# A decoder layer on one core: the first batch's projections, scores and product with v as plain f32 products

## What was changed

For the first batch alone, the products of q, k and v, of the context's projection, of the scores and of the probabilities with v are single f32 products on the raw operands, in place of three fp32r products. Their operands leave PSUM in one copy, by ScalarE (q, v transposed, two tiles of probabilities) or VectorE (k, two tiles), and need no low part; the loaded x and context of the first batch are not split. The plain tiles lie in buffers that are used later: transposed x in c_xn, transposed context in b_xn, q and k in upT, v in downT, the transposed probabilities in the x slots of batches 2 and 3, so that x/2 is loaded and two ternary weights are written only behind their last reader. The split of the weights W and q, k, v remains, and is first needed by the second batch. W.r moves to another PSUM bank and waits for the centred weights. x/0 transposed is loaded by SyncE's queue, and not by ScalarE's; the first loads stand in a new order. All five lists are new from the first to the last entry; their beginnings are shown.

```diff
-A_FRONT = """YP0/0 YP1/0 Q/0 K/0 V/0 VT/0 S0/0 S1/0 S2/0 S3/0 P0/0 P1/0 Q/1 K/1 P2/0 P3/0 V/1 YP0/1 VT/1 S0/1
+A_FRONT = """Q/0 K/0 V/0 VT/0 S0/0 YP0/0 S1/0 YP1/0 S2/0 S3/0 Q/1 P0/0 K/1 P1/0 V/1 P2/0 P3/0 YP0/1 VT/1 S0/1
-FRONT_BANKS = ["e", "b0", "a0", "a1", "g", "u", "d", "a0", "a1", "e", "g", "u", "d"]
+FRONT_BANKS = ["a0", "a1", "g", "e", "b0"]
+FRONT_TURN = ["u", "d", "a0", "a1", "e", "g", "u", "d", "a0", "a1", "g"]
...
+ACT_WHOLE = [("Q", 0), ("VT", 0), ("P0", 0), ("P2", 0)]
+DVE_WHOLE = [("K", 0), ("P1", 0), ("P3", 0)]
...
 PE_ORDER = """
-    W.colsum/0 E.YP0/0 E.YP1/0 A.Q/0 A.K/0 A.V/0 W.r/0 A.VT/0 A.S0/0 A.S1/0 A.S2/0 A.S3/0 A.P0/0 A.P1/0 A.Q/1
-    A.K/1 A.P2/0 A.P3/0 A.V/1 E.YP0/1 A.VT/1 A.S0/1 A.S1/1 A.H/0 A.S2/1 A.P0/1 E.YP1/1 A.Y0/0 A.Y1/0 A.S3/1
+    W.colsum/0 A.Q/0 A.K/0 E.YP0/0 A.V/0 W.r/0 E.YP1/0 A.VT/0 A.S0/0 A.S1/0 A.S2/0 A.S3/0 A.Q/1 A.P0/0 A.K/1
+    A.P1/0 A.V/1 A.P2/0 E.YP0/1 A.P3/0 A.VT/1 A.S0/1 A.S1/1 A.H/0 A.S2/1 A.P0/1 E.YP1/1 A.Y0/0 A.Y1/0 A.S3/1
...
 ACT_ORDER = """
-    W.cT0/0 A.xT0/0 A.xT1/0 W.cT1/0 W.hi/0 W.qkv/0 E.YP0/0 W.rh/0 A.Q/0 F.sum0/0 E.YP1/0 F.sum1/0 W.r/0 A.K/0
+    W.qkv/0 W.hi/0 A.Q/0 A.xT0/1 W.rh/0 W.wo/0 A.xT1/1 E.YP0/0 E.ctxT/1 W.r/0 E.YP1/0 A.VT/0 F.sum0/0 F.sum1/0
...
 DVE_ORDER = """
-    W.cT0/0 A.xT0/0 A.xT1/0 W.cT1/0 W.lo/0 W.centre/0 A.bn0/0 A.bn1/0 A.ag0/0 W.split/0 A.ag1/0 A.bn0/1 A.bn1/1
+    A.bn0/0 W.centre/0 A.ag0/0 A.bn1/0 W.split/0 A.ag1/0 W.lo/0 W.wo0/0 A.K/0 W.rs0/0 W.rl/0 A.bn0/1 W.rs1/0
...
+        xT_first = c_xn[:, :, :].rearrange("p t d -> p (t d)").rearrange("p (c s) -> p c s", c=DC)
+        ctxT_first = b_xn[:, :, :].rearrange("p t d -> p (t d)").rearrange("p (c s) -> p c s", c=DC)
+        qk_first = upT[:, :, :].rearrange("p c f -> p (c f)").bitcast(F32)
+        q_first, k_first = qk_first[:, 0:S], qk_first[:, S:2 * S]
+        v_first = downT[:, :, :].rearrange("p c d -> p (c d)").bitcast(F32)[:, 0:S]
+        pT_first = x_all[:, 2:4, :, :].rearrange("p a t d -> p (a t d)").rearrange("p (k q) -> p k q", k=T)
...
+                if n == 2:
+                    sp.wait_ge(a_filled, a_rank("H", 0))
...
+                if n == 0 and step[0] == "P":
+                    t = int(step[1])
+                    act.activation(pT_first[:, :, t * P:(t + 1) * P], src[:, :].rearrange("p (k q) -> p k q", k=T),
+                                   ACT.Copy).then_inc(a_his, 1)
+                elif n == 0 and step == "Q":
+                    act.activation(q_first.rearrange("d (t p) -> d t p", t=T), src[:, :].rearrange("d (p t) -> d t p", t=T),
+                                   ACT.Copy, scale=SCALE).then_inc(a_his, 1)
+                elif n == 0 and step == "VT":
+                    act.activation(v_first, src[:, :], ACT.Copy).then_inc(a_his, 1)
...
+                if j > 0:
+                    act.wait_ge(a_filled, a_rank(("S3", "H")[j - 1], 0))
...
+            def project_first(dst, step):
+                w = "QKV".index(step)
+                if step == "Q":
+                    pe.wait_ge(qkv_centred, 1)
+                for c in range(DC):
+                    if step == "Q":
+                        pe.wait_ge(xT0_loaded[c], 16)
+                    mm = pe.matmul(dst[:, :], wqkv_raw[:, c, w, :], xT_first[:, c, :], start=c == 0, stop=c == DC - 1)
+                return mm
...
-                    mm = product3(dst[:, :], q_hi[:, cols], q_lo[:, cols], k_hi[:, :], k_lo[:, :], True, True)
+                    if n == 0:
+                        mm = pe.matmul(dst[:, :], q_first[:, cols], k_first, start=True, stop=True)
+                    else:
+                        mm = product3(dst[:, :], q_hi[:, cols], q_lo[:, cols], k_hi[:, :], k_lo[:, :], True, True)
...
+                        if n == 0:
+                            mm = pe.matmul(dst[:, :], v_first[:, kc * DH:(kc + 1) * DH], pT_first[:, kc, :], start=kc == 0, stop=kc == T - 1)
+                            continue
...
+                    if n == 0:
+                        if c == 0:
+                            pe.wait_ge(ctxT0_loaded[k], 16)
+                        mm = pe.matmul(dst[:, :], W_raw[:, k * D + c * P:k * D + (c + 1) * P], ctxT_first[:, k, :], start=k == 0, stop=k == DC - 1)
+                        continue
...
-            def ctxT0_rest(c):
-                dve.wait_ge(ctxT0_his, c + 1)
-                dve.tensor_tensor(ctxT_lo[:, c, :], ctxT_raw[:, c, :], f32(ctxT_hi[:, c, :]), ALU.subtract).then_inc(ctxT0_split, 1)
-
-            def xT0_rest(c):
-                dve.wait_ge(xT_his, c + 1)
-                dve.tensor_tensor(a_xT_lo[:, c, :], a_xT_raw[:, c, :], f32(a_xT_hi[:, c, :]), ALU.subtract).then_inc(xT0_split, 1)
...
+                if step == "K" and n == 0:
+                    dve.wait_ge(a_filled, a_rank(step, n))
+                    dve.tensor_copy(k_first, src[:, :]).then_inc(a_los, 1)
+                elif step[0] == "P" and n == 0:
+                    dve.wait_ge(a_filled, a_rank(step, n))
+                    dve.tensor_copy(pT_first[:, :, int(step[1]) * P:(int(step[1]) + 1) * P],
+                                    src[:, :].rearrange("p (k q) -> p k q", k=T)).then_inc(a_los, 1)
```

More of the change, by code:

```diff
@@ L44, in a_tables @@
     later = A_NEXT.split() + [f"{step}/{n}" for n in range(2, 8) for step in A_STEPS.split()]
-    cycle = FRONT_BANKS[2:]
-    use = list(zip(front, FRONT_BANKS[:2] + [cycle[i % len(cycle)] for i in range(len(front) - 2)]))
+    use = list(zip(front, itertools.chain(FRONT_BANKS, itertools.cycle(FRONT_TURN))))
     turn = itertools.cycle(NEXT_BANKS)
@@ L63 @@
 A_LO = ["Q", "K", "VT", "P0", "P1", "P2", "P3", "H"]
-A_LO_PLACE = {key: i for i, key in enumerate(key for key in A_PLACE if key[0] in A_LO)}
+ACT_WHOLE = [("Q", 0), ("VT", 0), ("P0", 0), ("P2", 0)]
+DVE_WHOLE = [("K", 0), ("P1", 0), ("P3", 0)]
+A_HI_PLACE = {key: i for i, key in enumerate(key for key in A_PLACE if key[0] in A_LO and key not in DVE_WHOLE)}
+A_LO_PLACE = {key: i for i, key in enumerate(key for key in A_PLACE if key[0] in A_LO and key not in ACT_WHOLE)}
 B_LO = ["XT0", "XT1", "P0", "P1", "P2", "P3"]
@@ L84 @@
[L84 to L93, removed]
@@ new lines @@
+    A.P1/0 A.V/1 A.P2/0 E.YP0/1 A.P3/0 A.VT/1 A.S0/1 A.S1/1 A.H/0 A.S2/1 A.P0/1 E.YP1/1 A.Y0/0 A.Y1/0 A.S3/1
+    A.P1/1 F.total/0 A.P2/1 E.YP0/2 A.P3/1 A.H/1 B.XT0/0 B.XT1/0 E.YP1/2 A.Y0/1 A.Y1/1 B.XP0/0 A.Q/2 B.XP1/0
+    A.K/2 A.V/2 E.YP0/3 B.S0/0 B.S1/0 A.VT/2 A.S0/2 B.P0/0 B.S2/0 A.S1/2 B.P1/0 B.O0/0 A.P0/2 A.S2/2 B.S3/0
+    B.P2/0 A.P1/2 A.S3/2 B.O1/0 E.YP1/3 B.P3/0 A.P2/2 A.P3/2 B.O2/0 B.O3/0 B.XT0/1 A.H/2 B.XT1/1 E.YP0/4 A.Y0/2
+    A.Y1/2 B.XP0/1 C.g0/0 B.XP1/1 C.u0/0 A.Q/3 C.g1/0 C.u1/0 A.K/3 B.S0/1 C.g2/0 A.V/3 B.S1/1 C.u2/0 C.g3/0
@@ new lines @@
+    B.P0/1 B.S2/1 C.u3/0 A.VT/3 A.S0/3 B.P1/1 C.g4/0 C.u4/0 B.O0/1 B.S3/1 C.g5/0 B.P2/1 C.u5/0 A.S1/3 B.O1/1
+    A.P0/3 C.g6/0 B.P3/1 B.O2/1 C.u6/0 A.S2/3 A.P1/3 B.O3/1 A.S3/3 C.DN0/0 B.XT0/2 A.P2/3 B.XT1/2 C.g7/0 C.u7/0
+    C.DN1/0 E.YP1/4 A.P3/3 B.XP0/2 B.XP1/2 C.g0/1 C.u0/1 A.H/3 C.u1/1 C.g1/1 B.S0/2 C.DN2/0 A.Y0/3 B.S1/2 B.P0/2
+    A.Y1/3 C.DN3/0 C.u2/1 C.g2/1 B.S2/2 C.u3/1 B.P1/2 C.g3/1 B.O0/2 B.S3/2 C.g4/1 B.P2/2 C.u4/1 B.O1/2 C.u5/1
+    A.Q/4 C.g5/1 A.K/4 B.P3/2 B.O2/2 C.g6/1 A.V/4 B.O3/2 C.g7/1 C.DN0/1 B.XT0/3 B.XT1/3 C.u6/1 A.VT/4 A.S0/4
@@ new lines @@
+    E.YP0/5 B.XP0/3 C.u7/1 B.XP1/3 A.S1/4 A.P0/4 C.DN1/1 C.u0/2 C.g0/2 A.S2/4 C.u1/2 C.DN2/1 B.S0/3 C.g1/2
+    C.u2/2 B.S1/3 A.P1/4 B.P0/3 A.S3/4 B.S2/3 A.P2/4 C.g2/2 B.P1/3 B.O0/3 C.DN3/1 C.g3/2 A.P3/4 B.S3/3 B.P2/3
+    C.u3/2 A.H/4 C.g4/2 B.O1/3 C.u4/2 A.Y0/4 A.Y1/4 B.P3/3 C.g5/2 A.Q/5 B.O2/3 C.u5/2 A.K/5 C.g6/2 C.u6/2 A.V/5
+    B.O3/3 C.g7/2 B.XT0/4 B.XT1/4 C.DN0/2 A.VT/5 A.S0/5 C.u7/2 B.XP0/4 B.XP1/4 A.S1/5 C.g0/3 A.P0/5 C.u0/3
+    A.S2/5 C.DN1/2 C.g1/3 E.YP1/5 C.u1/3 B.S0/4 C.g2/3 B.S1/4 A.P1/5 C.u2/3 A.S3/5 B.P0/4 B.S2/4 C.DN2/2 B.P1/4
@@ new lines @@
+    A.P2/5 B.O0/4 C.u3/3 B.S3/4 B.P2/4 C.DN3/2 C.g3/3 A.P3/5 B.O1/4 C.g4/3 C.u4/3 A.H/5 C.u5/3 C.g5/3 B.P3/4
+    B.O2/4 A.Y0/5 C.g6/3 C.u6/3 A.Y1/5 C.DN0/3 C.u7/3 A.Q/6 A.K/6 B.O3/4 A.V/6 C.g7/3 C.DN1/3 B.XT0/5 B.XT1/5
+    A.VT/6 A.S0/6 C.g0/4 C.u0/4 B.XP0/5 A.S1/6 B.XP1/5 A.P0/6 A.S2/6 C.g1/4 E.YP0/6 C.u1/4 C.DN2/3 A.P1/6 A.S3/6
+    C.u2/4 C.g2/4 B.S0/5 B.S1/5 C.g3/4 A.P2/6 C.u3/4 C.DN3/3 A.P3/6 B.P0/5 B.S2/5 E.YP1/6 A.H/6 B.P1/5 B.O0/5
+    C.g4/4 A.Y0/6 A.Y1/6 B.S3/5 B.P2/5 C.g5/4 A.Q/7 B.O1/5 A.K/7 B.P3/5 B.O2/5 C.u4/4 B.O3/5 A.V/7 C.u5/4
@@ new lines @@
+    B.XT0/6 B.XT1/6 C.g6/4 C.u6/4 A.VT/7 A.S0/7 B.XP0/6 B.XP1/6 A.S1/7 C.u7/4 A.P0/7 C.g7/4 A.S2/7 E.YP0/7
+    A.P1/7 A.S3/7 B.S0/6 B.S1/6 A.P2/7 A.P3/7 C.u0/5 C.g0/5 B.P0/6 B.S2/6 A.H/7 C.g1/5 B.P1/6 B.O0/6 A.Y0/7
+    B.S3/6 C.u1/5 C.g2/5 B.P2/6 A.Y1/7 B.O1/6 C.u2/5 C.g3/5 B.P3/6 C.DN0/4 C.u3/5 E.YP1/7 C.g4/5 C.u4/5 B.O2/6
+    B.O3/6 C.g5/5 C.DN1/4 B.XT0/7 B.XT1/7 C.u5/5 C.DN2/4 C.g6/5 C.u6/5 B.XP0/7 B.XP1/7 C.DN3/4 C.g7/5 C.u7/5
+    C.DN0/5 C.u0/6 C.g0/6 C.g1/6 B.S0/7 C.u1/6 B.S1/7 C.DN1/5 B.P0/7 C.g2/6 B.S2/7 C.g3/6 C.u2/6 C.u3/6 B.P1/7
@@ new lines @@
```

(91 more changed lines are left out.)

243 lines of the change are left out of this document (67 added, 176 removed).

## The computation

```python
def _L0_attn_ref(x, head_dim_mask, w_q, w_k, w_v, w_o):
    q = jnp.einsum('bsh,hd->bsd', x, w_q)
    k = jnp.einsum('bsh,hd->bsd', x, w_k)
    v = jnp.einsum('bsh,hd->bsd', x, w_v)
    scores = jnp.einsum('bqd,bkd->bqk', q, k) * scale
    A = jax.nn.softmax(scores, axis=-1)
    h = jnp.einsum('bqk,bkd->bqd', A, v) * head_dim_mask
    return jnp.einsum('bsd,dh->bsh', h, w_o)

def _L0_xattn_ref(x, y, y_mask, W, b):
    x_proj = jax.nn.relu(jnp.einsum('bih,oh->bio', x, W) + b)
    y_proj = jax.nn.relu(jnp.einsum('bjh,oh->bjo', y, W) + b)
    scores = jnp.where(y_mask[:, None, :], -jnp.inf, jnp.einsum('bih,bjh->bij', x_proj, y_proj))
    return jnp.einsum('bij,bjh->bih', jax.nn.softmax(scores, axis=-1), y)

x = x + _L0_attn_ref(_layernorm(x), ...)
x = x + _L0_xattn_ref(_layernorm(x), ctx_1024, mask, W, b)
x = x + _L0_ffn_ref(_layernorm(x), w_gate, w_up, w_down)
```

## Baseline

| what | value |
|---|---|
| time, median of 3 runs | 382.35 us (381.49 to 382.92) |
| profiled execution, its own time | 382.19 us |
| its span in the trace | 380.2 us |
| TensorE busy (PE) | 364.1 us, 96% |
| VectorE (DVE), ScalarE (ACT), GpSimd (POOL) busy | 319.8, 320.0, 294.2 us |
| chain that ended last, share of PE | 79% |
| PE busy in the slices from 0 to 10, 10 to 20 and 20 to 30 us | 7.97, 7.77, 8.96 us |

### Profiler output for the unedited kernel

One profiled execution on the slowest core, in us unless ns is written; L12 is line 12 of the kernel. 1 busy time (PEld: TensorE's weight loads), 2 busy tenths in 40 slices (PEclk: granted clock), 3 DMA queues, 4 the chain that ended last, 5 costly groups with the idle time before them and its releaser, 6 DMA issues.

```text
span 380.2 us, 7393 instructions
## 1 busy us (share of the span) xinstructions
PE 364.1 (96%) x2113; PEld 284.7 (75%) x2142; DVE 319.8 (84%) x921; ACT 320.0 (84%) x598; POOL 294.2 (77%) x425
## 2 busy tenths in 40 slices
...
DMA packets 48167, 36.92 MB, mean 97 GB/s; under 512 B 39552, under 2 KB 41216, under 8 KB 47744
## 3 DMA queue, kind: packets, MB, share of 16 engines
...
## 4 chain that ended last, share of the span: by engine, by line
PE 79%; ACT 7%; DVE 5%; DMA 4%; issue 3%; POOL 1%; ACTq 0%; DVEq 0%; POOLq 0%; SPq 0%
PE b_bank L1047 9%; PE b_bank L1049 9%; PE b_bank L1048 9%; PE d_bank L1251 7%; PE a_bank L1047 6%; PE a_bank L1049 6%; PE a_bank L1048 6%; PE g_bank L1235 5%; PE u_bank L1235 5%; PE b_bank L1163 3%; PE a_bank L1093 3%; DMA a_xT_raw<-in_x_t 2%; PE e_bank L1047 1%; PE e_bank L1049 1%; PE e_bank L1048 1%
## 5 line engine op out<-in xcount | busy, mean ns | idle before, releaser
L674 POOL TENSOR_TENSOR c_work<-c_work 128x512 f32<-128x512 f32 x48 | 61.8, 1290 | 18.1 <-DVE c_work L1491 16.1
L716 POOL TENSOR_SCALAR c_work<-c_work,h_q 128x1024 f32<-128x1024 f32 x31 | 34.9, 1125 | 11.5 <-DVE h_q L1511 11.5
L1504 DVE TENSOR_REDUCE h_max<-c_work 128x1 f32<-128x1024 f32 x32 | 38.8, 1213 | 4.2 <-POOL c_work L674 3.6
L935 ACT ACTIVATE c_work<-g_bank,c_tanh_scale 128x512 f32<-128x512 f32 x52 | 36.0, 692 | 6.4 <-PE g_bank L1235 4.9
L1047 PE MATMUL b_bank<-ctx_hi,b_pT_hi 128*128 128x256 f32 x128 | 38.6, 302 | 0.0
L1491 DVE SCALAR_TENSOR_TENSOR c_work<-c_work,g_bank 128x512 f32<-128x512 f32 x52 | 35.3, 679 | 2.1 <-ACT c_work L935 1.8
L1049 PE MATMUL b_bank<-ctx_hi,b_pT_lo 128*128 128x256 f32 x128 | 36.1, 282 | 0.0
L1048 PE MATMUL b_bank<-ctx_lo,b_pT_hi 128*128 128x256 f32 x128 | 36.1, 282 | 0.0
L1251 PE MATMUL d_bank<-downT,c_half 128*128 128x256 bf16 x256 | 33.3, 273 | 1.5 <-ACT a_xT_raw L962 0.9
L945 ACT ACTIVATE c_half<-c_work 128x1024 bf16<-128x1024 f32 x28 | 29.7, 1066 | 4.1 <-POOL c_work L716 4.1
L1235 PE MATMUL g_bank<-gateT,xqT 128*128 128x512 bf16 x98 | 30.5, 381 | 1.5 <-ACT xqT L908 0.5
...
## 6 DMA issues: line engine op xcount, KB each, us to landing
...
```

Of the source, the lines that this page charges most:

```text
L674: pool.tensor_tensor(h[:, t % 2, half * HALF:(half + 1) * HALF], th[:, j % 2, :], up[:, j % 2, :], ALU.mult).then_inc(hs, 1)
L716: pool.tensor_scalar(h[:, t % 2, :], h[:, t % 2, :], h_q[:, t:t + 1], ROUND if n < LAST else ROUND_F16, ALU.mult, ALU.add).then_inc(h_roun ...
L935: act.activation(th[:, j % 2, :], gu_bank("g", j, n), ACT.Tanh, scale=c_tanh_scale[:, j // 2:j // 2 + 1]).then_inc(tanhs, 1)
L1504: dve.tensor_reduce(h_max[:, one], h[:, t % 2, :], AX.X, ALU.max, apply_absolute_value=True).then_inc(h_maxes, 1)
```

## Timing with the edit

Change in run time: -0.39%.

The changed kernel takes 379.99 us (median of 7, 379.88 to 380.70) beside 381.71 us (380.79 to 382.92) of the kernel before: ratio 0.9961, 95% interval 0.9947 to 0.9975. In a second comparison the ratio was 0.9973 (0.9961 to 0.9985). So the change is worth 0.3 to 0.4%, less than half a per cent either time.

What follows compares the result with a forecast made beforehand. TensorE was taken to bound the kernel nearly everywhere. About -1 us up to the scores, 0.8 back at the product with v, a 0.8 wait for r and shorter later waits summed to about -1.3: 381.0 us, between 377.0 and 385.3.

Steps and rivals of the forecast that it cites:

- The new order is worth little either way: After the front, where the stage is TensorE's: the changed order of steps was to gain or lose little.
- The front, forecast at 1.3 us by the sum: Work up to about 60 us: all gains and losses together were to save about 1.3 us, giving 381.0 us.
- a wait of 0.8 for r: Front: the chain of r was still to leave TensorE waiting about 0.8 us.
- as forecast (0.8): First batch's product with v: as plain products it was to give back 0.8 us of the lead.
- The step that failed: 25 to 60 us: ScalarE and VectorE losing about 4 and 5 us of work should shorten TensorE's 2 us of waits.
- its other terms for the front: Up to the scores +0.9, +2.0, -3.1, -0.9; then 0.8 back at the product with v, 0.8 wait for r.
- The price of a plain product: First batch's 18 products of 512 columns: some 0.2 us more each than three rounded ones, 3.6 us of TensorE in all.
- The first work starts 0.9 us later: Kernel's start: first work waits for the centred weights, ready at about 10.5 us, some 0.9 us later than before.
- If the clock stays up: First batch's four score tiles: with TensorE's clock not falling, 4.4 us of scores become some 3.5.
- The strongest way to the other side: First scores: r's chain keeps TensorE waiting, clock falls, scores take 7 us, not 4.4; 385 us. Chance of slower: 0.24.

## Review

### Why the prediction was nearly right in time and wrong in its reasons

**Main cause.** The gain of 0.3 to 0.4% is the new order of the later batches, together with the clock of TensorE, which no longer falls in the first scores. The changed front (the first batch's plain f32 products, with the order and loads that go with them up to 86 us) keeps the clock up, but costs about as much elsewhere. Shown by runs: the old products with the new order from 86 us on took 380.91 us against 381.31 (ratio 0.9981); the kernel before with eight extra products in TensorE's wait for v took 380.78 (0.9984); both together, still without a plain product, 379.59 against 381.52 (0.9960), while the changed kernel beside it took 380.57 (0.9973). The changed front with the old order took 381.54 against 381.31 (1.0015). Among executions with a mean granted clock of 0.998 or more the averages are 380.95 us for the kernel before, 379.96 with the new order alone and 381.6 with the changed front alone. Three-part products in the order of the changed front were not tried, so what the plain products cost apart from that order stays open.

**The time.** 381.0 us was forecast, with 382.35 known as the time before, so about 0.35% less; 380.0 and a ratio of 0.9961 were measured. The size came out, but as the sum of steps of which several missed, so it is partly luck.

**"The new order is worth little either way": wrong, and the largest miss.** From 169 to 319 us the same products took 149.7 to 150.4 us in three kernels with the old order and 148.7 to 149.1 us in four traces with the new one. From 72 us to the last product the old order took 304.1 to 304.5 us, the new one 303.0 to 303.5. The windows could not have told: TensorE shows as busy in both, 148.58 of the 150 us from 169 to 319 us before and 148.96 after, with some records missing in both traces. Matmuls overlap in the records (0.39 us long, 0.23 us apart), so a short stand between steps doesn't show as idle time. Cheaper neighbours do not explain the difference: an estimate that gives every step the median distance from its start to the next, by its kind and the sort of step behind it in all traces, comes to 148.4 us for the old list and 148.5 for the new one. So it lies in how long TensorE stands between steps; what it waits for there was not settled.

**The front, forecast at 1.3 us by the sum: its early lead came, and most of it was lost again.** The changed kernel led by 1.1 us behind the scores, as the sum had it (about 1 us), but from other parts: the waits from the first product to the transposes of v fell by 1.0 us (2.6 to 1.6), where about 3 had been forecast, less a wait of 0.8 for r, and the scores took 1.4 us less and not 0.9. Ahead of the product with v the lead was 1.8 us. Then that product cost 0.7 us more (1.76 to 1.05 us of lead, with one step of scores behind it), as forecast (0.8). The step that failed is that ScalarE's and VectorE's lost work would shorten the 2 us or so of TensorE's later waits. The forecast hung on it: without it its other terms for the front add up to 0.5 us more, not 1.3 us less (-1.1, 0.8 and 0.8). The work did go, 3.8 us of ScalarE's busy time and 5.5 of VectorE's over the whole kernel, but TensorE's waits between 25 and 60 us came to 2.3 us, in place of 2.4. In the changed kernel they are 1.5 us for a low part by VectorE, 0.5 us for a low part of the second batch's context by GpSimd and 0.3 us for a maximum. In the kernel before they were:

```profile
PE e_bank L1047 <- ACT yp_hi L860: 0.9, 1, 0.9
PE u_bank L1093 <- ACT a_p L838: 0.6, 1, 0.6
PE a_bank L1047 <- DVE hT_lo L1423: 0.6, 1, 0.6
PE a_bank L1093 <- DVE a_max L1432: 0.2, 1, 0.2
```

At 72 us 0.5 us of the lead was left, and against an old front with its wait filled the changed front is behind: 61.8 to 61.9 us from the first product to there, against 61.2 to 61.7.

**The price of a plain product: right.** Forecast at 0.2 us more each; measured 0.86 us from score to score against 0.68 for three parts at full clock, 0.18 more. The Trainium skill, "FP8 and Floating Point Precision", section "TensorE Precision Notes", says that a true FP32 product takes four passes through the array. The rows are near it: 0.86 us against 0.23 us for one fp32r part of the same 512 columns is a factor of 3.7.

**"The first work starts 0.9 us later": wrong.** It started at 9.68 us against 9.66, and at 8.9 to 9.8 us in the four traces of a changed front against 9.2 to 10.0 in the four of an old one. Centring of the weights began at 8.61 us in place of 9.52. Of this, 0.3 us is VectorE, which has no splits ahead of it. The other 0.6 us is not the new order of the loads: the column sums ahead of centring began at 7.11 us in place of 7.72, and in both kernels they follow at once on 14 warm-up products, whose 28 records start 0.21 us apart to the end before and 0.11 us apart for the last five after, a pace that varies from execution to execution:

```profile
1.59 6.34 PE L1256 MATMUL b_bank<-ones 128*128 128x128 f32 x28 [1.59 <-POOL ident L607]
...
1.59 5.69 PE L1296 MATMUL b_bank<-ones 128*128 128x128 f32 x28 [1.59 <-POOL ident L618]
```

In other traces of an old front the sums began at 7.08 to 7.51 us. The Trainium skill, "TensorE: Matmul & The Clock Gate", section "What's actually happening", says that the number of slow matmuls at a kernel's start varies from run to run of one kernel. The traces agree: of the 28 records, between 15 and all start at the slow pace.

**"If the clock stays up": it does, and that is a part of the gain, though not in every execution.** Of 57 executions of the kernel before, 36 had a mean granted clock of 0.994 to 0.996, and 21 of 0.998 or more; they took 381.66 and 380.92 us on average, so the fall goes with 0.7 us, some 0.5 us over all, which is also what the eight extra products in the wait gave back (380.78 against 381.31). In the profiled one the granted clock was 0.66 on average from 20 to 25 us, which makes the lower level (1.2 GHz of 2.4) for 3.4 of 5 us, behind a wait of 2.05 us. The changed kernel had 0.999 or more in all 19 executions; its front with the old order had 0.994 and 0.995 in 2 of 12.

**The strongest way to the other side (the clock falls and plain scores at half speed cost 385 us): not seen in any trace.** With the second context product moved ahead of r, TensorE stood 1.96 us before the transposes of v, and the granted clock stayed at 1.00 in the profiled execution. In 2 of 10 executions its mean was 0.996, and those took 1.6 us more (381.6 against 380.0), but no trace shows where it fell in them. The median, 380.06 us, is that of the changed kernel within the scatter.
